# Selective scans on Trainium2: decays between tokens from constant masks as the stationary matrix, and stepped inputs made by GpSimd

## The diff under test

The spans of decays no longer come from masked, stretched decays on TensorE's moving side. 56 constant masks (one for each query position, 128x128, bf16) are the stationary operands, loaded once into on-chip memory, and the decays themselves move: three bf16 pieces that add up to the fp32 value, for four units at once (48 columns). This is done in eight slices of seven query positions for each group of four units, two slices for each unit. Two unused rows hold ones and a large negative mask value, so that what must not be seen comes out as zero; the multiplication of the scores by the mask on VectorE goes. The four chunk sums are also made for four units at once, their exponentials in one instruction, and ScalarE copies the bf16 pieces together. GpSimd no longer makes the stretched decays and makes the stepped and the decayed inputs (`step_in`, `to_end`) in VectorE's place. The scans have four load buffers instead of three; a token's record has 48 values instead of 64, and VectorE makes it with fewer instructions in the stage before.

```diff
-REC = 5
-DT, DA_HIGH, DA_LOW, DA_REST, DA_REST2 = range(REC)
-RW = 64
+REC = 4
+DT, DA, DA_REST, DA_REST2 = range(REC)
+PIECES = REC - DA
+RW = REC * HEADS
...
-                ln, ser, raw = (mine(b, m) for b in (sp_["ln"], sp_["ser"], sp_["raw"]))
+                ln, ser = (mine(b, m) for b in (sp_["ln"], sp_["ser"]))
                 field = lambda r: records(m)[:, :, :, r * HEADS:(r + 1) * HEADS]
-                dve.tensor_tensor(raw, ln, ser, ALU.add).then_inc(raw_ready, 1)
-                dve.wait_ge(raw_ready, m * 3 + 1)
                 if m >= PAIRS - IN_IMAGE:
                     dve.wait_ge(a_taps, NB * N_A)
...
                     after(dve, rec_out, m * WAYS * 16)
                 split = lambda x: x.rearrange("p w (k h) -> p w k h", k=NDIR)
-                dve.tensor_copy(field(DT), split(raw)).then_inc(raw_ready, 1)
-                dve.wait_ge(raw_ready, m * 3 + 2)
-                dve.tensor_tensor(raw, raw, aneg[:].unsqueeze(1).to_broadcast(list(raw.shape)), ALU.mult).then_inc(raw_ready, 1)
-                dve.wait_ge(raw_ready, m * 3 + 3)
-                high_bits(dve, field(DA_HIGH), split(raw)).then_inc(rec_done, 1)
-                dve.tensor_tensor(field(DA_REST), split(raw), upper_half(split(raw)), ALU.subtract).then_inc(rec_done, 1)
-                dve.wait_ge(rec_done, m * 4 + 2)
-                low_part(dve, field(DA_LOW), split(raw), field(DA_HIGH)).then_inc(rec_done, 1)
+                dve.tensor_tensor(field(DT), split(ln), split(ser), ALU.add).then_inc(dt_ready, 1)
+                dve.wait_ge(dt_ready, m + 1)
+                rates = aneg[:].rearrange("p (k h) -> p k h", k=NDIR).unsqueeze(1).to_broadcast([TOK, len(pair_blocks(m)) * GB, NDIR, HEADS])
+                dve.tensor_tensor(field(DA), field(DT), rates, ALU.mult).then_inc(rec_done, 1)
+                dve.wait_ge(rec_done, m * 3 + 1)
+                dve.tensor_tensor(field(DA_REST), field(DA), upper_half(field(DA)), ALU.subtract).then_inc(rec_done, 1)
+                dve.wait_ge(rec_done, m * 3 + 2)
                 dve.tensor_tensor(field(DA_REST2), field(DA_REST), upper_half(field(DA_REST)), ALU.subtract).then_inc(rec_done, 1)
...
+class SpanMasks:
+    def __init__(self, S):
+        self.packed = S.sb("span_masks", [128, (SUMS + SIDE) * 128 // 2])
+        self.loaded = S.sem("span_masks_in")
+        self.masks = self.packed[:].bitcast(BF16)
+    def load(self, eng, a):
+        eng.dma_start(self.packed[:], a["span_masks"][:]).then_inc(self.loaded, 16)
+    def sums(self, kind):
+        return self.masks[:, kind * 128:(kind + 1) * 128]
+    def spans(self, q):
+        return self.sums(SUMS + q)
...
-        NBUF = 3
+        NBUF = 4
+        GROUP = 2 * PAIRS
+        NG = UNITS // GROUP
...
+        SLICE = 7
+        SLICES = SIDE // SLICE
+        LEAD = SLICES + 2
+        GH = GROUP * HEADS
         diff_ps = S.ps("diff", [128, 2, 512])
+        cum_ps = S.ps("cum", [128, 512])
...
+        def slices_of(n):
+            return range(min(2 * n + LEAD, NG * SLICES), min(2 * n + LEAD + 2, NG * SLICES))
...
+        def blank_buffers(eng, P, s):
+            ones = DI + P * RW + DA * HEADS
+            eng.memset(u[P][s][:, :, 0:ones], 0.0).then_inc(zero, 1)
+            eng.memset(u[P][s][:, :, ones:ones + HEADS], 1.0).then_inc(zero, 1)
+            eng.memset(u[P][s][:, :, ones + HEADS:], 0.0).then_inc(zero, 1)
+            eng.memset(bz[P][s][:], 0.0).then_inc(zero, 1)
...
         @block.gpsimd
         def _(pool):
-            def blank_buffers(s):
+            for s in range(NBUF):
                 for P in range(PAIRS):
-                    for t in (u, bz):
-                        pool.memset(t[P][s][:], 0.0).then_inc(zero, 1)
-            for s in range(NBUF - 1):
-                blank_buffers(s)
-            pool.wait_ge(c_in, 16)
+                    blank_buffers(pool, P, s)
             pool.wait_ge(blank, PAIRS + 1)
-            def steps(n):
+            def step_in(n):
                 P, c = unit(n)
                 wait_loaded(pool, n)
-                done(pool, diff_ready, n - PAIRS)
-                for part, r in ((w_high, DA_HIGH), (w_low, DA_LOW)):
-                    ins = pool.tensor_tensor(part[P][:], per_head(record(n, r), SIDE), seen.unsqueeze(1).to_broadcast([128, HEADS, SIDE]), ALU.mult)
-                ins.then_inc(w_ready[P], 1)
+                done(pool, yd_ready, n - PAIRS)
+                at = DI + P * RW + DT * HEADS
+                steps = buffer(u, n)[:, at:at + HEADS].unsqueeze(2).to_broadcast([128, HEADS, HP])
+                pool.tensor_tensor(heads(xdt[P][:]), heads(buffer(u, n)[:, 0:DI]), steps, ALU.mult).then_inc(xdt_ready[P], 1)
+            def to_end(n):
+                P, c = unit(n)
+                pool.wait_ge(ecum_ready, n // GROUP + 1)
+                done(pool, xdt_ready, n)
+                done(pool, st_ready, n - PAIRS)
+                to_the_end = decay(n, LATER).unsqueeze(1).unsqueeze(3).to_broadcast([128, 2, HEADS, HP2])
+                pool.tensor_tensor(xdd[P][:].rearrange("p t (h c) -> p t h c", h=HEADS), halves(xdt[P]), to_the_end, ALU.mult).then_inc(xdd_ready[P], 1)
             def keep(n):
                 P, c = unit(n)
+                pool.wait_ge(ecum_ready, n // GROUP + 1)
                 done(pool, s_ready, n - PAIRS)
-                done(pool, ecum_ready, n)
-                both = lambda t: t[:].rearrange("p d (h c) -> p (d h) c", h=HEADS)
-                whole = ecum[n % AHEAD][:, ALL:ALL + 2].rearrange("p d h -> p (d h)").unsqueeze(2).to_broadcast([128, 2 * HEADS, HP2])
-                pool.tensor_tensor(both(kept[P]), both(state[P]), whole, ALU.mult).then_inc(kept_ready[P], 1)
-            steps(0)
-            steps(1)
-            blank_buffers(NBUF - 1)
+                split = lambda t: t[:].rearrange("p d (h c) -> p d h c", h=HEADS)
+                whole = ecum[n // GROUP % 2][:, FORWARD:BACKWARD + 1, n % GROUP].unsqueeze(3).to_broadcast([128, 2, HEADS, HP2])
+                pool.tensor_tensor(split(kept[P]), split(state[P]), whole, ALU.mult).then_inc(kept_ready[P], 1)
+            step_in(0)
+            to_end(0)
             for n in range(UNITS):
                 keep(n)
-                if n + 2 < UNITS:
-                    steps(n + 2)
+                if n + 1 < UNITS:
+                    step_in(n + 1)
+                    to_end(n + 1)
...
             def turn(n):
                 P, c = unit(n)
                 wait_loaded(pe, n)
                 done(pe, m_ready, n - PAIRS)
-                pe.transpose(misc_ps[P][:, 0:128], buffer(bz, n).rearrange("p t n -> p (t n)"), ident[:])
-                for at, mask in ((UPTO, upto_b), (ALL, forward_b), (ALL + 1, backward_b), (LATER, later_b)):
-                    for r in (DA_HIGH, DA_REST, DA_REST2):
-                        ins = pe.matmul(misc_ps[P][:, CUM + at * HEADS:CUM + (at + 1) * HEADS], mask[:], upper_half(record(n, r)), start=(r == DA_HIGH), stop=(r == DA_REST2))
-                ins.then_inc(turned[P], 1)
-            def spans(n):
-                P, c = unit(n)
-                done(pe, w_ready, n)
-                done(pe, e_ready, n - 1)
-                for half in range(2):
-                    for part in (w_high, w_low):
-                        ins = pe.matmul(diff_ps[:, half, 0:HH * SIDE], later_r[:], part[P][:, half * HH:(half + 1) * HH].rearrange("p h q -> p (h q)"),
-                                        start=(part is w_high), stop=(part is w_low))
-                ins.then_inc(diff_ready[P], 1)
+                pe.transpose(misc_ps[P][:, 0:128], buffer(bz, n).rearrange("p t n -> p (t n)"), ident[:]).then_inc(turned[P], 1)
+            def sums(g):
+                pe.wait_ge(rates_ready, g + 1)
+                after(pe, ecum_ready, g)
+                for kind in range(SUMS):
+                    for r in range(PIECES):
+                        ins = pe.matmul(cum_ps[:, kind * GH:(kind + 1) * GH], span_masks.sums(kind), rates[g % 2][:, r].rearrange("p x h -> p (x h)"),
+                                        start=(r == 0), stop=(r == PIECES - 1))
+                ins.then_inc(summed, 1)
+            def spans(t):
+                g = t // SLICES
+                pe.wait_ge(rates_ready, g + 1)
+                after(pe, e_ready, t - 1)
+                for at in range(SLICE):
+                    for r in range(PIECES):
+                        ins = pe.matmul(diff_ps[:, t % 2, at * GH:(at + 1) * GH], span_masks.spans(t % SLICES * SLICE + at), rates[g % 2][:, r].rearrange("p x h -> p (x h)"),
+                                        start=(r == 0), stop=(r == PIECES - 1))
+                ins.then_inc(spanned, 1)
...
+            pe.wait_ge(span_masks.loaded, 16)
+            pe.wait_ge(blank, PAIRS + 1)
             turn(0)
+            sums(0)
+            turn(1)
+            for t in range(SLICES):
+                spans(t)
             scores(0)
-            spans(0)
-            turn(1)
```

(161 more changed lines are left out.)

36 lines of the change are left out of this document (8 added, 28 removed).

## What the kernel has to compute

```python
dA = dtc * A                                  # dtc: softplus step of each token
Acum = cumsum(dA, axis=-1)
diff = Acum[..., :, None] - Acum[..., None, :]
Lmat = where(tri, exp(diff), 0.0)
xdt = xc * dtc[..., None]
Y_diag = einsum('bcqhn,bcshn,bchqs,bcshp->bcqhp', Cc, Bc, Lmat, xdt)
decay_last = exp(Acum[..., -1:] - Acum)
states = einsum('bcqhn,bchq,bcqhp->bchpn', Bc, decay_last, xdt)
# scan over chunks: S = exp(Acum[..., -1]) * S + states, prev = S before each chunk
Y_off = einsum('bcqhn,bchpn,bchq->bcqhp', Cc, prev, exp(Acum))
y = Y_diag + Y_off
```

## The kernel as it stood

| what | value |
|---|---|
| median of 3 runs | 1151.61 us (1151.53 to 1160.9) |
| profiled execution, own time | 1153.48 us |
| its span, slowest core | 1151.7 us (cores 1132.8 to 1151.7) |
| TensorE busy, whole span | 947.4 us (82%) |
| VectorE / GpSimd / ScalarE busy | 722.6 / 613.1 / 516.0 us |
| first and last exponential of decays in the scans | 609.1 and 1033.2 us |
| skip groups on GpSimd in the window 620 to 1000 us | 25, of 1.02 us each |
| granted TensorE clock, mean of the cores | 0.911 to 0.928 |

### One profiled run, no edit

The page is one execution under the profiler, slowest core; times in us unless marked ns, Lnnn a source line. Parts: engine busy times, 40 slices in busy tenths (PEclk is TensorE's granted clock), DMA queues, the critical chain, the costliest instruction groups (busy, mean ns, idle before and its releaser), DMA issues. The chain is left out here.

```text
span 1151.7 us, 32487 instructions; the slowest of 8 cores (1132.8 to 1151.7 us)
## 1 busy us (share of the span) xinstructions
PE 947.4 (82%) x13046; PEld 834.8 (72%) x13046; DVE 722.6 (63%) x1345; ACT 516.0 (45%) x1251; POOL 613.1 (53%) x530
## 2 busy tenths in 40 slices
PE   2399995989968978998628999988999999980777
PEld 1377774979968845877627998877899888880555
DVE  2523220012137629789957899776899989983995
ACT  2144442534433226778733444433454444441554
POOL 2400000000014046745319997986999999993893
PEclk9999997989888978999777899887999999995899
DMA  8266787788511001353676356676654444418993
GB/s 189 84 180 191 183 199 195 199 216 212 141 44 47 1 32 52 117 179 110 179 215 167 105 140 181 154 223 170 173 140 135 128 129 131 125 49 184 241 261 94
DMA packets 139942, 169.72 MB, mean 147 GB/s; under 512 B 52465, under 2 KB 123409, under 8 KB 137858
## 3 DMA queue, kind: packets, MB, share of 16 engines
q1 hardware_dynamic: 138934, 155.15, 51.1%
q10 hardware_dynamic: 860, 12.51, 4.1%
HBM read 106.89 MB, written 67.95 MB: 152 GB/s over the span
## 5 line engine op out<-in xcount | busy, mean ns | idle before, releaser
L1538 ACT ACTIVATE sc_e<-sc_ps_diff 128x672 f32<-128x672 f32 x112 | 81.9, 731 | 233.3 <-PE sc_ps_diff L1453 233.3
L1490 PEld LDWEIGHTS sc_ps_yd<-sc_xdt,sc_m 64*56 64x56 f32 x5376 | 164.5, 132 | 16.0 <-issue 9.9
L1490 PE MATMUL sc_ps_yd<-sc_xdt,sc_m 64*56 64x32 f32 x5376 | 162.2, 215 | 9.4 <-issue 9.2
L1404 POOL TENSOR_TENSOR sc_w_high<-sc_u,sc_masks 128x672 fp32r<-128x672 f32 x112 | 147.7, 1319 | 14.2 <-PE sc_ps_diff L1453 11.7
L1404 POOL TENSOR_TENSOR sc_w_low<-sc_u,sc_masks 128x672 fp32r<-128x672 f32 x112 | 147.7, 1319 | 0.0
L108 POOL TENSOR_TENSOR mo_gl<-space,mo_gh 96x1344 fp32r<-96x1344 f32 x1 | 4.4, 4412 | 229.8 <-ACT mo_gh L705 229.8
L663 DVE TENSOR_TENSOR space<-tp_ps_tp,space 96x448 f32<-96x448 f32 x42 | 23.3, 613 | 136.9 <-PE tp_ps_tp L618 136.4
L1592 DVE TENSOR_TENSOR sc_m<-sc_e,sc_ps_misc 128x672 f32<-128x672 f32 x112 | 95.1, 849 | 20.8 <-ACT sc_e L1538 20.7
L1453 PE MATMUL sc_ps_diff<-sc_w_high,sc_later_r 128*128 128x336 f32 x224 | 85.8, 387 | 18.9 <-POOL sc_w_low L1404 18.8
L653 ACT COPY tp_o<-tp_ps_op 56x896 f32<-56x896 f32 x36 | 59.4, 1651 | 88.8 <-PE tp_ps_op L608 88.8
L1414 POOL TENSOR_TENSOR sc_kept<-sc_state,sc_ecum 128x384 f32<-128x384 f32 x112 | 94.9, 848 | 2.7 <-DVE sc_state L1607 2.5
(11 more groups left out here) (225 smaller groups left out, 2604.4 us busy)
## 6 DMA issues: line engine op xcount, KB each, us to landing
so_y<-y SPq DMA_DIRECT2D x56, 336.0 KB, 13.2
sc_u<-u SPq DMA_DIRECT2D x56, 224.0 KB
sc_u<-u SPq DMA_DIRECT2D x112, 112.0 KB
y<-sc_y SPq DMA_DIRECT2D x56, 168.0 KB
y<-sc_y SPq DMA_DIRECT2D x112, 84.0 KB
u<-space SPq DMA_DIRECT2D x16, 448.0 KB, 5.8
toeplitz<-tables SPq DMA_DIRECT2D x56, 126.0 KB
gated_w<-pr_xo SPq DMA_DIRECT2D x56, 126.0 KB
```

Of the source, the lines that this page charges most:

```text
L1404: ins = pool.tensor_tensor(part[P][:], per_head(record(n, r), SIDE), seen.unsqueeze(1).to_broadcast([128, HEADS, SIDE]), ALU.mult)
L1490: ins = pe.matmul(yd_ps[half * HALF:half * HALF + SIDE, cols], m_[P][rows, h], xdt[P][rows, cols], start=True, stop=True)
L1538: act.activation(e[P][:].rearrange("p (t h) q -> p t (h q)", t=2), diff_ps[:, :, 0:HH * SIDE], ACT.Exp).then_inc(e_ready[P], 1)
```

## Timing with the edit

The edit cost 3.7% of the run time.

The changed kernel takes 1195.3 us (median of 4 runs, 1192.03 to 1197.41) against 1151.9 us before: a ratio of 1.037, 95% interval 1.034 to 1.040. It is slower, and outside the range of 1120 to 1172 us. The profiled execution has a span of 1191.3 us on its slowest core (cores 1172.7 to 1191.3 us).

The account below looks back on a forecast made before the run. The prediction took TensorE alone to bound the scans, at about 3.55 us a unit; its terms (-8, +4, -3, +3 and -3 us) summed to -7 us, giving 1144 us, range 1120 to 1172 us.

Parts of the forecast that it names:

- GpSimd and VectorE stop bounding the scans: Scans: GpSimd falls from 3.7 us to about 2.9 us a unit, VectorE loses three of seven instructions; neither bounds a unit.
- A small bf16 product of 48 columns costs 25 to 28 ns: TensorE in the scans: each span product takes 25 to 28 ns, so 42 products and 3 sums add 1.1 to 1.25 us.
- TensorE's unit becomes about 3.55 us: TensorE in the scans: a unit goes from 3.35 us to about 3.55 us, losing 0.9 us and gaining 1.1 to 1.25 us.
- TensorE alone bounds the scans: Scans: with GpSimd and VectorE no longer bounding a unit, TensorE's unit of about 3.55 us alone sets the pace.
- the sum of -7 us: Whole kernel: -8 us second half, +4 us first units, -3 us middle, +3 us start, -3 us record arithmetic.
- The first 28 units lose 4 us: Start of the scans, where TensorE sets the pace: each of 28 units loses 0.15 us, +4 us.
- The second half of the scans gains 8 us: Second half of the scans, where GpSimd set the pace: some 53 units gain 0.15 us each, -8 us.
- Late loads stretch the middle: Middle 28 units: late loads stretch them to over 4 us; fourth buffer and shorter records gain only 3 us.
- The start, +3 us: Start of the scans: more blank buffers and a first group of four units delay it, +3 us.
- the stage ahead, -3 us: Before the scans: shorter record arithmetic gives -3 us.
- The strongest way to the other side: TensorE in the scans: span products of 35 ns or more, or longer half clock; unit 3.9 us, kernel near 1175 us.

## Afterwards

### Why the prediction was wrong

The cause of the slowdown is the supply of TensorE's instructions. The change puts 228 TensorE instructions into a unit of the scans (one of 112 pairs of chunks) where 170 were, and about five that wait come on top in both. In units without gaps TensorE now uses up a block of 256 in 3.8 to 4.0 us instead of about 4.9 (256/175 of 3.35 us). The next block lands a median 2.7 us after the one ahead is entered, and at the gaps its instructions ran 1.1 to 1.6 us after it had landed: 3.8 to 4.4 us together, as long as a block lasts or longer. In the kernel before the same sum is 3.4 to 3.9 us (2.2 us to the landing and 1.2 to 1.7 us), well under 4.9. So TensorE stood still for over 0.25 us at 36 boundaries of blocks on a core (34.5 us) where it had stood still at 5 (7.9 us). Two runs show the cause from both sides. With the same columns of the changed kernel moved by 14 products for each unit instead of 42 (172 instructions; its decays are less exact) the kernel took 1130.5 us, with 7.6 gaps; 0.23 us of its gain in a unit is shorter work of TensorE. With each state product of the kernel before split in two, which adds 32 instructions and 0.02 us to a unit and leaves nothing out, that kernel took 1167.0 us against 1153.3, a ratio of 1.015, with 14.5 gaps.

The Trainium skill (Runtime: NRT & Kernel Launch, Instruction fetch mechanics) says that instructions are refilled in 16 KiB blocks of 256 and that the next is fetched while the current one executes. The trace agrees: all 287 gaps lie a multiple of 256 records apart, and the transfer of a block started a median 1.6 us after the one ahead was entered. The same section calls the cost of a boundary "mostly hidden"; here it is not, with 34.5 us a core, and the measurement decides.

Point by point:

- **GpSimd and VectorE stop bounding the scans: right.** In gaps of over 0.25 us TensorE waited 17.6 us a core for others before and 0.0 us after, and GpSimd is busy for 15.1 of 20 us where it was busy for all 20.
- **A small bf16 product of 48 columns costs 25 to 28 ns: right.** 42 took 1.05 us, 25 ns each.
- **TensorE's unit becomes about 3.55 us: right for a unit without gaps**, 3.47 us, and 3.76 us in the one of four that also makes the sums (899.87 to 903.63 us in the timeline of after), 3.54 us on average. The forecast had added 1.1 to 1.25 us for 0.9 us and so 3.55 to 3.70 us; it took the low end, and the low end was right.
- **"TensorE alone bounds the scans", and the sum of -7 us built on it: wrong.** This is the step that failed. It took the issue of 25 ns for a product as if instructions were always there. The sum has no term for their supply. Counting every delay of over 40 ns at a boundary of blocks, the supply measured 10.1 us a core before and 46.2 us after: +36 us. With it the scans come out: +36 us of block delays, 112 x about 0.17 us = +19 us of longer units, -17.6 us of waits for GpSimd, and about -2 us for half clock (half of 37.4 - 33.7 us) make +35 us, against a measured 449.5 - 416.6 = +33 us. The terms are rough: the nine slices of spans made ahead of the first unit, 189 products or 4.7 us, are missing from the last units. With a start 3.7 us later the mean core ran 36.6 us longer; the slowest core, by which the time is taken, 39.6 us in the profiled executions.
- **The first 28 units lose 4 us: right in sign, a quarter of the size.** They took 115.7 us instead of 100.0. Block gaps there grew from 1.3 to 10.2 us.
- **The second half of the scans gains 8 us: wrong in sign.** Its 56 units took 208.7 us instead of 199.2, with 10.2 us of block gaps where there had been 0.1. The forecast was also too large without them: it put a unit of the kernel before at 3.7 us there, and the distance from one unit to the next was 3.60 us in the mean of the cores, so dense units of 3.54 us would have gained about 3 us.
- **Late loads stretch the middle, and with the fourth buffer and shorter records it gains 3 us: the reading missed in the main.** Four of the stops there in the kernel before were blocks of instructions that came late, not data; the profile had them as "issue", 9.2 us in 4 waits on the slowest core. The one at 783 us, 3.6 us long, is what stood ahead of the half clock that was read as the mark of a late load. One stop on that core, 4.4 us at 717 us, did go back to data: GpSimd had waited 6.0 us for the input of a skip group. Without its later loads the kernel before gained 13.5 us. The middle 28 units took 125.1 us instead of 117.4.
- **The start, +3 us, and the stage ahead, -3 us: not separable.** The first product that applies the decays in the scans came at 618.8 us instead of 615.1 us, mean over the cores. The time behind the scans is the same (110.5 us).
- **The strongest way to the other side (35 ns a product, half clock): did not happen.** The products stayed at 25 ns and half clock in the scans did not grow (33.7 against 37.4 us). The time ended higher than the 1175 us of that case for another reason.

What stays open is what delays the single block: leaving the later loads out of the changed kernel brought the median landing from 2.74 to 2.20 us and the gaps from 36 to 15, with a time of 1165.2 us, so data traffic is a large part, but which transfers stand ahead of a fetch is not in the trace. About 5 us that the kernel with 14 wider products gained in the scans, beyond its block gaps, its shorter unit and half clock, have no cause shown; delays of 0.04 to 0.25 us at blocks, 11.7 us in the changed kernel and 2.7 us there, can be part of them.

### What to carry to other kernels

Count the instructions of an engine for each microsecond, not only their time. Where products are so small that each is bound by its issue (here 12.5 ns an instruction, two for a product), 256 instructions can last no longer than their successors take to arrive (here 3.8 to 4.0 against 3.8 to 4.4 us), and a stage that moves data at the same time can stall there, as this one did. In the profile the sign is a wait for "issue" that cuts a run of equal instructions at an arbitrary place, and that returns at a fixed number of instructions. What helped here was wider products with the same columns in fewer instructions. A path with more work for other engines but fewer instructions for TensorE can beat one that looks faster: the kernel before did.

### What the runs showed of the hardware that was not expected

- The transfer of a block of 256 TensorE instructions (16 KB) started a median 1.6 us after the block ahead was entered in the changed kernel, and in no run more than 1.6 us before it. It landed 1.7 to 2.7 us after that entry (medians of the runs), and at the gaps TensorE went on 0.9 to 1.8 us after the landing (1.4 us in the median). With 0.26 instead of 0.49 of DMA share it landed 0.54 us sooner.
- Splitting 16 fp32 state products of 192 columns into 32 of 96 brought the unit from 3.35 to 3.37 us at the full clock, but cost 1.5% of the kernel, with 14.5 block gaps a core instead of 5.0.
- Every one of the 50 stretches at a granted clock of 0.5 in the scans of the changed kernel stood behind a stop of TensorE of 1.0 us or more at a border of blocks: late instructions cost clock as well as time.
- A bf16 product of 144 columns with its 128x128 weights took 64 ns (14 in 0.89 us), against 75 ns for the three of 48 columns that it replaced.
